# Inverse square roots of a fused attention and expert layer: from ScalarE and VectorE to a GpSimd power

## What was changed

Each inverse square root becomes one GpSimd instruction, a power with a tensor of exponents that holds -0.5. ScalarE's two instructions and VectorE's three are dropped for each. The power for `root1` stands in GpSimd's list behind the fourth mask, the one for `root2` behind the seventh. `root2` gets two buffers that alternate by batch.

```diff
-            def newton(k, s, value, guess, a, b, result):
-                if k == 0:
-                    v.scalar_tensor_tensor(a, guess, -0.5, guess, ALU.mult, ALU.mult).then_inc(s.sem, 1)
-                elif k == 1:
-                    v.tensor_tensor(b, value, a, ALU.mult).then_inc(s.sem, 1)
-                else:
-                    v.scalar_tensor_tensor(result, b, 1.5, guess, ALU.add, ALU.mult).then_inc(s.sem, 1)
...
# VectorE, one pass
-                newton1(m, 0)
                 if has_j:
                     router_weights(j, p, 1)
-                newton1(m, 1)
                 if has_n:
                     rope_sum(n)
-                newton1(m, 2)
...
-                if has_n:
-                    newton2(n, 0)
                 if has_m:
                     router_var(m, p, 0)
-                if has_n:
-                    newton2(n, 1)
                 if has_h:
                     output_norm(h, q)
                 if has_n:
-                    newton2(n, 2)
-                    hidden_std(n)
+                    hidden_std(n, q)
...
# ScalarE, one pass
-                roots1(m, 0)
-                roots1(m, 1)
...
-                if has_n:
-                    roots2(n, 0)
-                    roots2(n, 1)
...
# GpSimd
+            def power1(m):
+                pool.wait_ge(s_root1_in.sem, s_root1_in.at(m, 1))
+                if exists(m - 1):
+                    pool.wait_ge(s_ms.sem, s_ms.at(m - 1, 2))
+                g_.tensor_tensor(root1[:], root1_in[:], minus_half[:], ALU.pow).then_inc(s_root1.sem, 1)
+
+            def power2(n, p):
+                pool.wait_ge(s_root2_in.sem, s_root2_in.at(n, 1))
+                g_.tensor_tensor(root2[p][:], root2_in[:], minus_half[:, 0:NV + NT], ALU.pow).then_inc(s_root2.sem, 1)
...
                     rope_sin(n)
                 if has_j:
                     mask(j, 1, 1)
+                power1(m)
+                if has_j:
                     mask(j, 2, 0)
                     mask(j, 2, 1)
                     mask(j, 3, 0)
+                if has_n:
+                    power2(n, q)
+                if has_j:
                     mask(j, 3, 1)
```

More of the change, by code:

```diff
@@ L137, in build @@
         root1_in = sb("root1_in", [128, NM + 2 * NT])
[L138 to L141, removed]
         root1 = sb("root1", [128, NM + 2 * NT])
+        minus_half = sb("minus_half", [128, NM + 2 * NT])
         rms, rstd_f, rstd_x = root1[:, 0:NM], root1[:, NM:NM + NT], root1[:, NM + NT:NM + 2 * NT]
@@ L157, in build @@
         root2_in = sb("root2_in", [128, NV + NT])
[L158 to L162, removed]
+        root2 = [sb(f"root2_{p}", [128, NV + NT]) for p in range(2)]
         std = sb("std", [128, NV])
@@ L206, in build @@
         vz_zeroed = signal("vz_zeroed", 1)
+        minus_half_done = signal("minus_half_done", 1)
         w1_centred = signal("w1_centred", 1)
@@ L232, in build @@
         s_root1_in = signal("s_root1_in", 1)
-        s_root1_ln = signal("s_root1_ln", 1)
-        s_root1_r = signal("s_root1_r", 1)
-        s_root1 = signal("s_root1", 3)
+        s_root1 = signal("s_root1", 1)
         s_xn = signal("s_xn", NT)
@@ L258, in build @@
         s_root2_in = signal("s_root2_in", 1)
-        s_root2_ln = signal("s_root2_ln", 1)
-        s_root2_r = signal("s_root2_r", 1)
-        s_root2 = signal("s_root2", 3)
+        s_root2 = signal("s_root2", 1)
         s_std = signal("s_std", 1)
@@ L379, in setup_first @@
                 link(v.memset(root1_in[:], 1.0))
+                v.memset(minus_half[:], -0.5).then_inc(minus_half_done.sem, 1)
                 link(v.memset(std_cols[:], 0.0))
@@ L484, in input_norm @@
             def input_norm(n, p):
-                dve.wait_ge(s_root1.sem, s_root1.at(n, 3))
+                dve.wait_ge(s_root1.sem, s_root1.at(n, 1))
                 if s_base0.due(n - 2, 1):
@@ L541, in rms_norm @@
             def rms_norm(n):
-                dve.wait_ge(s_root1.sem, s_root1.at(n + 1, 3))
+                dve.wait_ge(s_root1.sem, s_root1.at(n + 1, 1))
                 dve.wait_ge(s_rope_qk.sem, s_rope_qk.at(n, 1))
@@ L591, in _, with hidden_std @@
             std_high = std_cols[:, :, 0:EXPERTS]
-            def hidden_std(n):
-                dve.wait_ge(s_root2.sem, s_root2.at(n, 3))
-                v.tensor_tensor(std[:], root2_in[:, 0:NV], root2[:, 0:NV], ALU.mult).then_inc(s_std.sem, 1)
+            def hidden_std(n, p):
+                dve.wait_ge(s_root2.sem, s_root2.at(n, 1))
+                v.tensor_tensor(std[:], root2_in[:, 0:NV], root2[p][:, 0:NV], ALU.mult).then_inc(s_std.sem, 1)
             def std_columns(n, k):
@@ L610, in _, with router_logits @@
             both, square = [128, NT, EXPERTS], [128, NT, EXPERTS, EXPERTS]
-            def router_logits(n, k):
+            def router_logits(n, p, k):
                 if k == 0:
-                    dve.wait_ge(s_root2.sem, s_root2.at(n, 3))
+                    dve.wait_ge(s_root2.sem, s_root2.at(n, 1))
                     for t in range(NT):
-                        v.scalar_tensor_tensor(lg2[:, t, :], logits0[:, t, :], root2[:, NV + t:NV + t + 1], router_b[:],
+                        v.scalar_tensor_tensor(lg2[:, t, :], logits0[:, t, :], root2[p][:, NV + t:NV + t + 1], router_b[:],
                                                ALU.mult, ALU.add).then_inc(s_lg.sem, 1)
@@ L670, in router_weights @@
                         v.scalar_tensor_tensor(scale_e[p][:, t, :], chosen[:, t, :], gate_inv[:, t:t + 1],
-                                               root2[:, t * EXPERTS:(t + 1) * EXPERTS], ALU.mult,
+                                               root2[p][:, t * EXPERTS:(t + 1) * EXPERTS], ALU.mult,
                                                ALU.mult).then_inc(s_scale_e.sem, 1)
@@ L712, in output_norm @@
             def output_norm(j, p):
-                dve.wait_ge(s_root1.sem, s_root1.at(j + 3, 3))
+                dve.wait_ge(s_root1.sem, s_root1.at(j + 3, 1))
                 if s_ffn_g.due(j - 1, 1):
@@ L735, in batch @@
                 if has_j:
-                    router_logits(j, 2)
+                    router_logits(j, p, 2)
                 if has_m:
@@ L795, in batch @@
                 if has_n:
-                    newton2(n, 2)
-                    hidden_std(n)
+                    hidden_std(n, q)
                     std_columns(n, 0)
-                    router_logits(n, 0)
+                    router_logits(n, q, 0)
                 if has_j:
@@ L803, in batch @@
                 if has_n:
-                    router_logits(n, 1)
+                    router_logits(n, q, 1)
                     router_rank(n, 0)
@@ L815, in _ @@
             a.preload_act_table_set("natural_log_exp_and_others")
[L818 to L826, removed]
             def xt_high(n, p):
@@ L836, in squares @@
                 a.activation(qk_sq[:], qk[:], ACT.Square).then_inc(s_qk_sq.sem, 1)
[L838 to L844, removed]
             def x_high(n, p):
@@ L1031, in setup_first @@
             def setup_first():
+                pool.wait_ge(minus_half_done.sem, 1)
                 g_.memset(b_raw[:], 0.0).then_inc(b_zeroed.sem, 1)
```

## What the kernel has to compute

```python
xn = layernorm(x)                               # (x - mean) / sqrt(var + eps)
# attention, 16 heads of 8
q, k, v = xn @ Wq.T + bq, xn @ Wk.T + bk, xn @ Wv.T + bv
q, k = rope(rmsnorm(q, norm_w)), rope(rmsnorm(k, norm_w))   # rsqrt(mean(q*q) + eps) for each head
pattern = square(q @ k.T / 8) * causal
attn = xn + (pattern @ v) @ Wo.T
# four experts, top two of them used
g = softmax(layer_norm(xn, rn_g, rn_b) @ router_w.T)
w, idx = top_k(g, 2);  w = w / (sum(w) + eps)
hid = relu(layer_norm(xn @ w1[e], ln_g, ln_b))  # for each expert e, 256 hidden features
out = sum over the two experts of w * (hid @ w2[e])
result = x + attn + layer_norm(out, on_g, on_b)
```

## Baseline

| what | value |
|---|---|
| time, median of 3 runs | 678.36 us (677.44 to 678.74) |
| profiled execution: span | 676.7 us |
| TensorE matmul busy | 577.8 us (85%) |
| VectorE (DVE) busy | 613.7 us (91%) |
| ScalarE (ACT) busy | 434.4 us (64%) |
| GpSimd (POOL) busy | 329.7 us (49%) |
| VectorE waits for TensorE's expert outputs (`combine`) | 19.2 us in 33 waits |
| TensorE waits for VectorE: accumulation / stack / variances | 25.0 / 17.8 / 14.3 us |
| ScalarE logarithms and exponentials for the roots, busy | 9.1 + 9.1 us (68 columns), 6.8 + 6.8 us (10 columns) |
| one batch: start of `rope_cos` on VectorE to the next one | 302.80 to 322.53 us, so 19.73 us |
| in that batch: starts of the Newton steps' three instructions and of the instruction after each | wide: 306.29, 306.43; 306.54, 306.69; 307.29, 307.43; narrow: 312.05, 312.26; 312.38, 312.46; 312.97, 313.18 |

### Its profile

The page is one execution under the profiler, slowest core; times in us unless marked ns, Lnnn a source line. Parts: engine busy times, 40 slices in busy tenths (PEclk is TensorE's granted clock), DMA queues, the critical chain, the costliest instruction groups (busy, mean ns, idle before and its releaser), DMA issues. The chain is left out here.

```text
span 676.7 us, 20356 instructions
## 1 busy us (share of the span) xinstructions
PE 577.8 (85%) x6239; PEld 443.9 (66%) x6239; DVE 613.7 (91%) x2701; ACT 434.4 (64%) x813; POOL 329.7 (49%) x427
## 2 busy tenths in 40 slices
PE   3379889998988899898889989888998988899884
PEld 2157666767666676766667676666767666676763
DVE  7869999999999999999999999999999999999973
ACT  3147667666666766666666666666666666666662
POOL 5333445554444555444455545445554544555543
PEclk9569999999999999999999999999999999999999
DMA  5000000000000000000000000000000000000000
GB/s 152 8 9 2 17 17 12 15 18 16 8 16 16 8 16 16 16 8 16 16 8 16 16 16 8 16 16 8 15 16 16 8 16 16 9 14 8 8 11 16
DMA packets 21049, 11.02 MB, mean 16 GB/s; under 512 B 1680, under 2 KB 20884, under 8 KB 21024
## 3 DMA queue, kind: packets, MB, share of 16 engines
q1 hardware_dynamic: 21024, 10.70, 5.5%
HBM read 6.51 MB, written 4.19 MB: 16 GB/s over the span
## 5 line engine op out<-in xcount | busy, mean ns | idle before, releaser
L971 POOL TENSOR_SCALAR_AFFINE_SELECT probs<-probs 128x512 f32<-128x512 f32 x256 | 173.6, 678 | 293.1 <-ACT probs L883 290.6
L883 ACT ACTIVATE probs<-ps_s 128x768 f32<-128x768 f32 x256 | 202.5, 806 | 0.8 <-PE ps_z L1180 0.6
L1208 PE MATMUL ps_o<-w_sb,hid_t 128*128 128x128 f32 x1024 | 144.6, 284 | 25.3 <-DVE acc L692 25.0
L1208 PEld LDWEIGHTS ps_o<-w_sb,hid_t 128*128 128x128 f32 x1024 | 123.9, 191 | 40.4 <-issue 25.1
L890 ACT ACTIVATE hid_t<-ps_h 128x512 f32<-128x512 f32 x128 | 75.3, 589 | 63.3 <-PE ps_o L1208 32.2
L1180 PE MATMUL ps_z<-probs,vz 128*32 128x256 f32 (+1 forms) x2048 | 109.6, 332 | 2.2
L1180 PEld LDWEIGHTS ps_z<-probs,vz 128*32 128x32 f32 x2048 | 53.5, 109 | 49.0 <-POOL probs L971 15.4
L692 DVE SCALAR_TENSOR_TENSOR acc<-ps_o,scale_e,acc 128x128 f32<-128x128 f32 x192 | 57.8, 341 | 21.9 <-PE ps_o L1208 19.2
L1097 PE MATMUL ps_h<-xt_h,w_h 128*128 128x256 f32 x256 | 75.5, 295 | 0.0
L1195 PE MATMUL ps_h<-std_t,b_rows 128*128 128x256 f32 x256 | 72.2, 282 | 0.0
L1099 PE MATMUL ps_h<-xt_h,w_l 128*128 128x256 f32 x256 | 71.9, 281 | 0.0
(11 more groups left out here) (134 smaller groups left out, 1280.8 us busy)
## 6 DMA issues: line engine op xcount, KB each, us to landing
x_in<-in_L_attn_x SPq DMA_DIRECT2D x32, 128.0 KB, 2.2
out<-y SPq DMA_DIRECT2D x32, 128.0 KB, 1.8
w_raw<-in_L_ffn_w SPq DMA_DIRECT2D x1, 512.0 KB, 4.0
ln_g_all<-in_L_ffn_ln_g SPq DMA_DIRECT2D x1, 512.0 KB, 5.3
w_sb<-in_L_ffn_w SPq DMA_DIRECT2D x1, 512.0 KB, 5.2
consts<-in_constants SPq DMA_DIRECT2D x1, 90.0 KB, 2.6
w_raw<-in_L_attn_Wq SPq DMA_DIRECT2D x1, 64.0 KB
w_raw<-in_L_attn_Wk SPq DMA_DIRECT2D x1, 64.0 KB
```

Source lines behind the costliest of these rows:

```text
L883: a.activation(probs[g % 2][:, heads, :], ps_s[:, heads, 0:3 * 128], ACT.Square, scale=1.0 / (DH * QK_SCALE * QK_SCALE)).then_inc(s_probs. ...
L971: g_.affine_select(out=diagonal, in_=diagonal, compare_op=ALU.is_ge, fill=0.0, base=0, pattern=[[0, 2], [0, 2], [1, 128]], channel_multipl ...
L1208: last = t_.matmul(ps_o[:, t * D:(t + 1) * D], hid_t[e % 2][:, at:at + 128], w2_sb[:, e * CH + c, :], start=(c == 0), stop=(c == CH - 1))
```

## Expected

The prediction took a tangle of VectorE and TensorE to bound the steady loop. Saving 0.9 us and losing 0.45 us left 0.45 us gained a batch, 14 us in all, hence 664 us, range 645 to 705.

## Timing with the edit

Change in run time: +56.2%.

The changed kernel takes 1060.38 us (1059.77 to 1060.54, 4 runs) against 678.55 us for the kernel before on the same chip: the ratio is 1.562, 95% interval 1.560 to 1.564. It is 381.8 us slower, 11.9 us a batch.

What follows compares the result with a forecast made beforehand.

Steps and rivals of the forecast that it cites:

- the size of the power: Two GpSimd powers added a batch: assumed 0.8 us for the 68 columns and 0.3 us for the 10.
- The narrow range: Whole kernel: predicted time 664 us, range 645 to 705 us.
- The rival that was named: Wide GpSimd power of about 2.2 us: VectorE stands 1.85 us, masks come late, end near 709 us; chance of slower 0.36.
- what the change takes away: Six VectorE instructions a batch removed: 0.9 us a batch, 29 us over 32 batches; removed ScalarE instructions mostly off the path.
- how the power would hold the others: Around the rope sum, VectorE stands from about 306.45 to the wide power's end near 306.9: 0.45 us lost.
- the slack for the narrow power: The 10-column power on GpSimd, assumed 0.3 us, falls into GpSimd's slack.

## Looking back

### Why the prediction was wrong

**The main cause.** A GpSimd power over 68 columns takes 11.25 us. It stands in the middle of the loop, and TensorE waits 9.8 us a batch for its end; a batch takes 30.65 us where it took 19.73 us. 10.9 us in 32 batches are 349 us; another 32.1 us are waits for the power before the first full pass and behind the last (11.4 us of the first router variance, 20.7 us of the last two output norms). Together that is 381 us, nearly all of the measured loss of 381.8 us. With a multiply in place of the power and everything else as in the change, the kernel took 650.98 us; with only the 68-column roots put back to ScalarE and VectorE it took 679.18 us.

**The step that failed: the size of the power.** The forecast had 0.8 us for the wide power and 0.3 us for the narrow one, a few times a multiply. They took 11.25 and 1.96 us. The only GpSimd rows at hand were multiplies, additions and masks; they say what those cost (a multiply 2.3 ns a column) and nothing of a power, which took 160 ns a column. The narrow range rested on that guess. The rival that was named, a power of 2.2 us with an end near 709 us, had the direction right and the price of the power five times too low.

The Trainium skill, page "GPSIMD Engine Reference", section 3.1, gives 4497 ns for a `tensor_tensor` addition of 2048 f32 columns on GpSimd, by estimate 2.2 ns a column, and the multiply of this case agrees (2.3 ns a column). Section 4.1 of that page of the Trainium skill calls GpSimd about two times slower than VectorE for elementwise work with two inputs. In the runs here the operation mattered far more than that factor: on the same engine and the same 68 columns the power took 11.25 us and a multiply 0.33 us.

**Right: what the change takes away.** The forecast counted 0.9 us of VectorE time a batch, 29 us in all, by the spacing of starts and not by the sum of the durations (42.8 us). With a multiply in place of the power, two GpSimd instructions of 0.33 and 0.21 us, VectorE's whole busy time fell by 30.8 us (613.7 to 582.9 us) and the kernel gained 27.2 us. That fits VectorE's time being on the path. It is a net figure, and in part luck: the rope sum, now beside the masks, took 1.09 us instead of 0.69 us, and `rms_norm`, no longer beside them, 0.68 us instead of 1.09 us; the forecast had neither shift, and they about cancel. What the ScalarE instructions were worth by themselves was not measured.

**Wrong: how the power would hold the others.** The forecast let GpSimd hold VectorE back for the length of the power, as an addition did before (a four-column instruction of VectorE ended with it, 0.70 us after its start). The power does not do that: the rope sum began 0.33 us after a power's start and took 0.68 us, against 0.69 us before. What holds is plainer. `rms_norm` needs the result (VectorE waited 326.2 us for it), and four of the eight masks stand behind the power in GpSimd's list (TensorE waited 313.6 us for them). Each alone is enough: the kernel before with the power added at its place, its result unused, took 1017.33 us; the changed kernel without the masks behind the power took 1056.5 us, where the kernel before without those masks took 652.99 us. The forecast named late masks only in its rival and put them at nothing in its own sum; the wait of `rms_norm` for the result it did not name at all.

**Wrong in a small thing: the slack for the narrow power.** The forecast let it fall into GpSimd's idle time. With the narrow power alone the kernel took 679.18 us, 0.16% (0.07 to 0.26%) more than before: VectorE waited 16.5 us for it, about as much as its Newton step had cost (0.50 us a batch by spacing of starts, 16.0 us).

**Not foreseen: TensorE's clock.** After the wait TensorE works on at half its clock: in one batch the granted clock was 0.50 to 0.51 from the power's end at 509.2 us to 517.0 us, and 1.00 from there on. The same stretch of matmuls, between two groups of transposes, took 4.25 us in place of 2.40 us. So part of what each batch loses is not the wait itself but the slow work behind it, about 1.9 us in this stretch. Over the whole run the same 6239 matmuls kept TensorE busy 657.6 us in place of 577.8 us; how much of these 79.8 us lies on the path is open, since no run took the clock's part away by itself.

### What to carry to other kernels

Before work is moved to another engine, the operation itself has to be priced there, by a row of the same operation; a row of a cheaper one on that engine gives only a lower bound, and where none exists the range has to reach as far as the guess can be wrong. A slow instruction in an ordered list holds the others in two ways: those that need its result wait, and so do those that need the work behind it. Here the two ran side by side, and taking one of them away brought little as long as the other was there. Idle time summed over a run, here half of GpSimd's, does not say that there is room for a long instruction: a power whose result nobody used cost 339 us.

### What the runs showed of the hardware that was not expected

- The power on GpSimd takes 11.25 us for 68 columns and 1.96 us for 10 (11.246 to 11.262 us and 1.954 to 1.978 us over all batches), about 350 ns and 160 ns a column. A multiply of the same shapes took 0.326 and 0.210 us.
- During the power VectorE's instructions with two inputs in SBUF run unhindered. In the kernel that adds the 68-column power without using its result, the rope sum took 682 to 687 ns and `rms_norm` 691 to 695 ns in all 32 batches, both within the power; beside GpSimd's masks `rms_norm` takes 1.09 us on average in the kernel before. With a multiply in the power's place the rope sum, then beside the masks, also took 1.09 us on average. The Trainium skill, page "SBUF — State Buffer", section "SBUF: two separate sides", says that such a VectorE instruction and a GpSimd instruction that reads SBUF share a port pair, and that whichever starts first has it for its whole instruction. The masks agree with that here; the power, which also reads SBUF, does not, and the measurement decides.
